# An AdaLN and quantised FFN kernel: an earlier square root, earlier scaled weights, and another chunk order of the down projection

## What was changed

In the first layer, the square root stands ahead of the high half of a part of x instead of behind it; the second block's scaled weights are rounded ahead of the load of the Tanh table (ScalarE), and their low half is taken ahead of the second group's low halves (VectorE). In the down projection, the chunks are multiplied in another order, the work on the pieces is dealt out anew (VectorE quantises eight of twelve, GpSimd widens two and begins after VectorE's last quantised piece), each engine has its own order, and TensorE does nine products to stay warm instead of five before the first.

```diff
--- before.py
+++ after.py
@@ -100,11 +100,16 @@
 
 
 
-    pieces = [(0, 0, 0, "dve", "dve"), (0, 0, 1, "dve", "pool"), (0, 1, None, "act", "act"),
-              (0, 2, None, "dve", "pool"), (0, 3, None, "dve", "dve"), (0, 4, None, "act", "act"),
-              (None, IF, None, "act", "pool"),
-              (1, 0, None, "dve", "dve"), (1, 1, None, "dve", "pool"), (1, 2, None, "act", "act"),
-              (1, 3, None, "dve", "pool"), (1, 4, None, "act", "act")]
+    pieces = [(0, 2, None, "dve", "dve"), (None, IF, None, "dve", "dve"), (0, 0, 0, "act", "act"),
+              (0, 3, None, "act", "dve"), (0, 0, 1, "act", "act"), (0, 4, None, "dve", "act"),
+              (0, 1, None, "act", "act"),
+              (1, 2, None, "dve", "act"), (1, 3, None, "dve", "act"), (1, 0, None, "dve", "pool"),
+              (1, 4, None, "dve", "act"), (1, 1, None, "dve", "pool")]
+    chunks = [[2, IF, 0, 3, 4, 1], [IF, 2, 3, 0, 4, 1]]
+
+    def piece(b, i, h=None):
+
+        return next(q for q in pieces if q[:3] == (b, i, h))
 
     def piece_for(n, i):
 
@@ -494,9 +499,9 @@
             unscaled_hi()
             x0a_hi(0)
             x0a_hi(1)
-            x0b_hi(0)
             act.wait_ge(s2_ready, 1)
             act.activation(col("rt", 0, 4), col("s2", 0, 4), ACT.Sqrt).then_inc(rt_ready, 1)
+            x0b_hi(0)
             x0b_hi(1)
             act.wait_ge(wa1T_ps, 1)
             copy(wa1T[:], blocks(2), wa1T_ready)
@@ -506,8 +511,8 @@
             act.wait_ge(m_ps, 1)
             copy(mh[:], blocks(3), mh_ready)
             x1_hi(1)
+            scaled_hi(1)
             act.activation(col("junk"), ones[:, 0:1], ACT.Tanh)
-            scaled_hi(1)
             mixed_hi(1)
             layer0_out(0)
             mixed_hi(2)
@@ -625,13 +630,28 @@
                 copy(downT[:, :, c * P:(c + 1) * P],
                      ps[:, down_bank[c], :].bitcast(BF16)[:, 0:IC * P].rearrange("p (i n) -> p i n", i=IC), downT_ready)
             act.wait_ge(ih_ready, 1)
-            for q in pieces:
-                if q[3] == "act":
-                    act.activation(piece_of(hi8, hir, q), piece_of(hid, hidr, q), ACT.Copy,
-                                   scale=col("ih")).then_inc(rounded["act"], 1)
-                if q[4] == "act":
-                    act.wait_ge(rounded[q[3]], rounded_upto(q, q[3]))
-                    copy(piece_of(hq, hqr, q), piece_of(hi8, hir, q), hq_ready["act"])
+
+            def quantise(*which):
+                q = piece(*which)
+                act.activation(piece_of(hi8, hir, q), piece_of(hid, hidr, q), ACT.Copy,
+                               scale=col("ih")).then_inc(rounded["act"], 1)
+
+            def widen(*which):
+                q = piece(*which)
+                act.wait_ge(rounded[q[3]], rounded_upto(q, q[3]))
+                copy(piece_of(hq, hqr, q), piece_of(hi8, hir, q), hq_ready["act"])
+
+            quantise(0, 0, 0)
+            quantise(0, 3)
+            widen(0, 0, 0)
+            quantise(0, 0, 1)
+            widen(0, 0, 1)
+            quantise(0, 1)
+            widen(0, 4)
+            widen(0, 1)
+            widen(1, 2)
+            widen(1, 3)
+            widen(1, 4)
 
         @block.vector
         def _(dve):
@@ -723,8 +743,8 @@
             scale_rows(1)
             dve.wait_ge(mh_ready, 1)
             low(flat(ml[:]), ps[:, 3, :], flat(mh[:]), ml_ready)
+            scaled_lo(1)
             mixed_lo(1)
-            scaled_lo(1)
             scale_h0()
             layer0_add(0)
             mixed_lo(2)
@@ -1013,15 +1033,28 @@
                 dve.scalar_tensor_tensor(out=t, in0=ps[:, out_bank(n, c, s), s], scalar=col("dsc", c), in1=t,
                                          op0=ALU.mult, op1=ALU.add).then_inc(yT_ready, 1)
 
-            for q in pieces:
-                if q[3] == "dve":
-                    dve.tensor_scalar(piece_of(hi8, hir, q), piece_of(hid, hidr, q), col("ih"), None,
-                                      ALU.mult).then_inc(rounded["dve"], 1)
-                if q[4] == "dve":
-                    dve.wait_ge(rounded[q[3]], rounded_upto(q, q[3]))
-                    dve.tensor_copy(piece_of(hq, hqr, q), piece_of(hi8, hir, q)).then_inc(hq_ready["dve"], 1)
-                if q == pieces[0]:
-                    link(dve.tensor_scalar(col("dsc", 0, 2), wsc[:, 12:14], col("hs"), None, ALU.mult))
+            def quantise(*which):
+                q = piece(*which)
+                dve.tensor_scalar(piece_of(hi8, hir, q), piece_of(hid, hidr, q), col("ih"), None,
+                                  ALU.mult).then_inc(rounded["dve"], 1)
+
+            def widen(*which):
+                q = piece(*which)
+                dve.wait_ge(rounded[q[3]], rounded_upto(q, q[3]))
+                dve.tensor_copy(piece_of(hq, hqr, q), piece_of(hi8, hir, q)).then_inc(hq_ready["dve"], 1)
+
+            quantise(0, 2)
+            quantise(None, IF)
+            link(dve.tensor_scalar(col("dsc", 0, 2), wsc[:, 12:14], col("hs"), None, ALU.mult))
+            widen(0, 2)
+            widen(None, IF)
+            widen(0, 3)
+            quantise(0, 4)
+            quantise(1, 2)
+            quantise(1, 3)
+            quantise(1, 0)
+            quantise(1, 4)
+            quantise(1, 1)
             for n in range(NH):
                 for c in range(DC):
                     if (n, c) == (NH - 1, DC - 1):
@@ -1111,10 +1144,15 @@
                 pool.tensor_tensor(hidden(u), upc[:, m % 2, :], sil[:, u % 4, :], ALU.mult).then_inc(hid_pool, 1)
             pool.wait_ge(hid_pool, len(POOL_UNITS))
             pool.wait_ge(ih_ready, 1)
-            for q in pieces:
-                if q[4] == "pool":
-                    pool.wait_ge(rounded[q[3]], rounded_upto(q, q[3]))
-                    pool.tensor_copy(piece_of(hq, hqr, q), piece_of(hi8, hir, q)).then_inc(hq_ready["pool"], 1)
+
+            def widen(*which):
+                q = piece(*which)
+                pool.wait_ge(rounded[q[3]], rounded_upto(q, q[3]))
+                pool.tensor_copy(piece_of(hq, hqr, q), piece_of(hi8, hir, q)).then_inc(hq_ready["pool"], 1)
+
+            pool.wait_ge(rounded["dve"], sum(q[3] == "dve" for q in pieces))
+            widen(1, 0)
+            widen(1, 1)
 
 
         @block.tensor
@@ -1505,12 +1543,12 @@
             pe.wait_ge(downT_ready, 1)
             pe.wait_ge(hm_ready, NMAX + 1)
             spread_max(col("hm"), HMAX_BANK).then_inc(hmT_ps, 1)
-            keep_warm(WARM_BANK, 5)
+            keep_warm(WARM_BANK, 9)
 
             awaited = set()
 
             def product(n, c, i, s=slice(0, HALF)):
-                first, last = (0, IF) if n < 2 else (IF, IF - 1)
+                first, last = chunks[n // 2][0], chunks[n // 2][-1]
                 dst, w = ps[:, out_bank(n, c, s), s], slice(c * P, (c + 1) * P)
                 ends = dict(start=(i == first), stop=(i == last))
                 q = piece_for(n, i)
@@ -1533,24 +1571,22 @@
 
             pe.wait_ge(downT_ready, DC)
             pe.wait_ge(*up_read(NU - 1))
-            for i in range(IF):
+            for i in chunks[0]:
                 for n in range(2):
                     for c in range(DC):
                         product(n, c, i)
-            for n in range(2):
-                for c in range(DC):
-                    product(n, c, IF)
-                    product_or_first_half(n + 2, c, IF)
-            for i in range(2):
+                        if i == IF:
+                            product_or_first_half(n + 2, c, IF)
+            for i in chunks[1][1:3]:
                 for n in range(2, NH):
                     for c in range(DC):
                         product_or_first_half(n, c, i)
             for n in range(2, NH):
                 for c in range(DC):
-                    for i in range(2, IF):
+                    for i in chunks[1][3:]:
                         product_or_first_half(n, c, i)
             pe.wait_ge(yT_ready, 1)
-            for i in [IF] + list(range(IF)):
+            for i in chunks[1]:
                 product(NH - 1, DC - 1, i, quarter[1])
 
 
```

## The computation

```python
w = scale * weight[:, :, :, 0] * y[:, None, :]
dnorm = jax.lax.rsqrt(jnp.sum(w * w, axis=2, keepdims=True) + 1e-08)
w = w * dnorm
...
def _act_fake_quant(x, clip_factor):
    scale = jax.nn.sigmoid(clip_factor) * jnp.max(jnp.abs(x)) / QMAX
    return jnp.clip(_ste_round(x / scale), -QMAX - 1.0, QMAX) * scale
...
xq = _act_fake_quant(x, clip_x[0])
gate = jnp.einsum('bsh,ih->bsi', xq, _weight_fake_quant(w_gate))
up = jnp.einsum('bsh,ih->bsi', xq, _weight_fake_quant(w_up))
h = _act_fake_quant(jax.nn.silu(gate) * up, clip_down[0])
return jnp.einsum('bsi,hi->bsh', h, _weight_fake_quant(w_down))
```

## Where the time went without the edit

| | |
|---|---|
| median of 3 runs | 211.78 us (211.73 to 211.93) |
| the profiled execution's own time | 212.41 us |
| its span in the profile | 210.6 us |
| PE busy | 200.6 us (95%) |
| DVE busy | 163.1 us (77%) |
| ACT busy | 112.8 us (54%) |
| POOL busy | 95.4 us (45%) |
| granted TensorE clock | 1.0 |

### Profiler output for the unedited kernel

How to read it: one execution, slowest core, us unless ns; L and a number is a source line. 1 busy time by engine, 2 the same in 40 slices (tenths; PEclk the granted TensorE clock), 3 DMA queues, 4 the chain that set the end, 5 groups by cost and what they waited for, 6 DMA issues and landing times.

```text
span 210.6 us, 3671 instructions
## 1 busy us (share of the span) xinstructions
PE 200.6 (95%) x1398; PEld 168.4 (80%) x1402; DVE 163.1 (77%) x335; ACT 112.8 (54%) x180; POOL 95.4 (45%) x103
## 2 busy tenths in 40 slices
PE   7989999999999999999999999999999899989694
PEld 2778898889999999999999999999999554434232
DVE  3386788996689478697696886958679699988995
ACT  5288655661347536173181541905418699973970
POOL 3017314430003518059288294693962009673570
PEclk9999999999999999999999999999999999999999
DMA  5999402910000000000101001000000000000028
GB/s 147 356 396 372 178 2 78 324 39 0 3 0 0 3 0 0 3 2 5 33 3 25 9 2 37 3 12 19 3 0 0 2 3 0 2 0 3 0 85 314
DMA packets 12305, 12.96 MB, mean 62 GB/s; under 512 B 3968, under 2 KB 9600, under 8 KB 12288
## 3 DMA queue, kind: packets, MB, share of 16 engines
q1 hardware_dynamic: 12144, 12.72, 18.1%
q10 hardware_dynamic: 144, 0.01, 0.1%
HBM read 9.91 MB, written 2.10 MB: 57 GB/s over the span
## 4 chain that ended last, share of the span: by engine, by line
PE 70%; DVE 18%; ACT 4%; DMA 3%; issue 2%; SPq 1%; POOL 1%; DVEq 0%; ACTq 0%
PE ps L1141 49%; PE ps L1457 9%; DMA xn<-in_x 3%; PE ps L1310 3%; DVE hi L1018 2%; PE ps L1522 2%; PE ps L1125 2%; PE ps L1362 2%; DVE hmax L975 2%; DVE hq L1022 1%; DVE downT L821 1%; DVE ctl L647 1%; ACT xh L451 1%; PE ps L1275 1%; PE ps L1281 1%
## 5 line engine op out<-in xcount | busy, mean ns | idle before, releaser
L542 ACT ACTIVATE prob<-prob 128x512 f32<-128x512 f32 x32 | 19.8, 620 | 35.4 <-DVE prob L844 35.4
L1141 PE MATMUL ps<-xh,x1h 128*128 128x256 f32 x128 | 37.0, 289 | 0.1
L1089 POOL TENSOR_TENSOR ptl<-prob,pth 128x512 fp32r<-128x512 f32 x16 | 20.3, 1296 | 35.4 <-ACT pth L451 35.4
L1141 PE MATMUL ps<-xh,x1l 128*128 128x256 f32 x128 | 36.1, 282 | 0.0
L1141 PE MATMUL ps<-xl,x1h 128*128 128x256 f32 x128 | 36.1, 282 | 0.0
L1141 PE MATMUL ps<-vh,ptl 128*128 128x258 f32 x112 | 31.6, 282 | 0.0
L821 DVE TENSOR_REDUCE downT<-ps 128x256 f32<-128x1024 f32 x16 | 19.4, 1214 | 10.4 <-PE ps L1141 10.4
L1141 PEld LDWEIGHTS ps<-xh,x1h 128*128 128x128 f32 x128 | 24.4, 190 | 0.6 <-DVE xl L802 0.6
L1141 PEld LDWEIGHTS ps<-xl,x1h 128*128 128x128 f32 x128 | 24.4, 191 | 0.0
L1141 PEld LDWEIGHTS ps<-xh,x1l 128*128 128x128 f32 x128 | 24.4, 191 | 0.0
L1089 POOL TENSOR_TENSOR ptl<-prob,xh 128x512 fp32r<-128x512 f32 x13 | 16.5, 1300 | 17.2 <-ACT xh L451 17.2
(11 more groups left out here) (226 smaller groups left out, 554.9 us busy)
## 6 DMA issues: line engine op xcount, KB each, us to landing
xTs<-in_x_turned SPq DMA_DIRECT2D x4, 512.0 KB, 9.1
result<-x1T SPq DMA_DIRECT2D x7, 256.0 KB, 2.1
xn<-in_x SPq DMA_DIRECT2D x4, 256.0 KB, 5.9
xn<-in_x SPq DMA_DIRECT2D x2, 512.0 KB, 7.7
wdn<-in_L_ffn_w_down SPq DMA_DIRECT2D x1, 704.0 KB, 6.3
wgn<-in_L_ffn_w_gate SPq DMA_DIRECT2D x1, 640.0 KB, 4.5
wun<-in_L_ffn_w_up SPq DMA_DIRECT2D x1, 640.0 KB, 5.4
a<-in_L_ffn_aux_weight SPq DMA_DIRECT2D x2, 256.0 KB, 6.1
```

The costliest lines, as they stand in the source:

```text
L542: act.activation(prob[:, 2 * k:2 * k + 2, :], prob[:, 2 * k:2 * k + 2, :], ACT.Exp, scale=ATT_SCALE).then_inc(p_ready, 1)
L1089: pool.tensor_tensor(ptl[:, g % 2, 2 * k:2 * k + 2, :], prob[:, 2 * k:2 * k + 2, :], pth[g % 2][:, 2 * k:2 * k + 2, :].bitcast(F32), ALU.s ...
L1141: last = pe.matmul(dst, a, b, start=(n == 0), stop=(n == len(passes) - 1))
```

## On the chip

Change in run time: -0.72%.

The changed kernel takes 210.28 us (median of four; 210.11 to 210.84) against 211.75 us for the kernel before (median of four), a ratio of 0.9928 with a 95% interval of 0.9912 to 0.9943: 1.5 us less (1.2 to 1.9). The span of the profiled execution falls from 210.6 to 209.0 us; the granted clock is 1.0 in both.

A forecast was written before the change was run, and what follows sets the result against it. The prediction took the kernel to be bound by TensorE, nearly always busy between waits at the start and the end. Sum: 211.78 - 0.95 (start) - 0.1 (end) = 210.7 us, range 210.0 to 211.5.

The forecast's parts named there:

- the start: First layer: TensorE's idle time ahead of the norm rows and the second block's product shrinks; together about 0.95 us.
- the end: Down projection: worth between -0.2 and +0.3 us, likelier the former; taken as -0.1 us.
- two chains of waits: Start and end of the kernel: in each TensorE runs out of fed data; between them it is nearly always busy.
- The root: Start: square root done near 9.2 us, TensorE's 0.83 us idle ahead of the norm rows goes; 0.5 us carried.
- The scaled weights: Start: made early, their low half no longer keeps the second block's product waiting; its 0.46 us idle time goes.
- Moves all that follows: After the start: the gain of about 0.95 us is kept, since TensorE is nearly always busy until the end.
- the later transfer: Start: ScalarE waits for it until 12.18 us before making the scaled weights' high half, so not all 0.83 us carries.
- VectorE's sum: End: eight quantised pieces at 0.74 us each and three conversions, from 194.33 us, end near 202.5.
- both forecast times: End: GpSimd's two conversions end at 205.0 us at their old mean of 1.24 us, or 204.5 at 0.97 each.
- the even point: End: GpSimd's conversions ending at 204.7 us would be even, with ten products instead of sixteen following, 0.20 us each.
- The other side: End: GpSimd's last conversion or ScalarE's five conversions a microsecond later gives back all of the start: 211.9 us; slower 0.07.

## Afterwards

### Why the prediction was right, and which term was wrong

Forecast were 210.7 us, with 0.95 us from the start and 0.1 from the end; measured are 210.28 us, 1.47 us less than before. The direction held, and so did the picture of two chains of waits. The sum came nearer than its terms: the start was taken too high and the end too low, and that the two errors largely cancel is luck. The main cause is in two parts. The end gives 0.6 us by the trace (0.81, 0.45 to 1.17, when it is changed alone), because TensorE's products no longer wait for GpSimd's conversions, and these no longer run while VectorE quantises. The start gives about 0.6 us (0.59, 0.25 to 0.93, when it is changed alone), mainly because the square root no longer stands behind a copy that waits for a transfer: with the root moved alone it is 0.70 us.

- **The root.** Forecast: TensorE's idle 0.83 us ahead of the norm rows goes, and 0.5 of it carries on. Right: the idle time went, and the root moved alone made the kernel 0.70 us faster (0.42 to 0.98), an interval that holds the 0.5.
- **The scaled weights.** Forecast: the second block's product loses its wait of 0.46 us, and that adds to the root's gain. The wait did go, but the sum didn't hold: the weights moved alone gave 0.51 us (0.25 to 0.76), and root and weights together 0.59 us (0.25 to 0.93), no more than the root alone. The moved low half runs while GpSimd subtracts and took 2.73 us in place of 0.68, so that VectorE's next work, the mixed low halves of the second group, comes later than it does with the root alone (7.6 us behind the copy of the second block's first x in place of 6.8); and behind the product VectorE's list leads, not TensorE. How much the weights add once the root is moved lies below what these intervals resolve.
- **"Moves all that follows."** This held: from VectorE's work near 26 us to its last add it took 180.5 to 180.6 us in the kernel before and with the root moved, the weights moved, or both. What was too high is the 0.95 us itself. With root and weights moved, the chain no longer begins at the copy that the root stood behind but at the later transfer that the prediction named as what holds back the scaled weights' high half. From there to the work at 26 us it takes 14.06 us, against 17.01 from the first copy before; with the two copies 2.06 to 2.38 us apart that leaves an estimated 0.6 to 0.9 us. The difference of the two traces at the rounding scale, 0.83 us, lies in that range, but compares two executions whose transfers landed at different times.
- **The end.** This is the term that was mis-sized: forecast 0.1 us less, measured 0.62 (13.29 to 12.67 us from the rounding scale to the last add; 13.29 to 12.68 with the end changed alone). The step that failed is VectorE's sum: eight quantisations at 0.74 us each and three conversions, done 8.2 us after the scale. It was done after 7.46, because in a row the quantisations follow each other every 0.66 to 0.67 us: the next starts before the one ahead has ended. GpSimd's last conversion ended 9.7 us after the scale, ahead of both forecast times (10.2 and 10.7). The rule behind it, that sixteen products after that conversion become ten and the even point is 10.4 us, gives 0.7 us at 9.7, which is close. In part that is luck too: GpSimd is no longer on the chain, and with its wait removed, so that its last conversion ended 9.34 us after the scale, TensorE's 35 products on end took 7.18 us as against 7.19. In the new order TensorE's own products set the end.
- **Why the end pays.** In the kernel before TensorE began its 53 products 1.09 us after the scale and needed 12.18 us, with waits for GpSimd's conversions in between, the longest 1.11 us; now it begins after 2.43 and needs 10.22. And the two engines held each other up: VectorE's conversion of a 128x1024 piece beside GpSimd's took 1.41 us, and 0.69 without; GpSimd's took 1.51 beside VectorE's work and 1.04 alone. With GpSimd's wait for VectorE's last piece removed, one quantisation of VectorE took 1.53 us in place of 0.75, its adds began 0.78 us later, and the stretch was 13.24 us: 0.57 of the gain was gone. With one conversion moved from VectorE to GpSimd, VectorE had less to do and was done 0.24 us later. So in the new order holding GpSimd back is not a cost but what most of the gain hangs on; what it would be worth in the old order was not tried. The Trainium skill, "SBUF — State Buffer", § SBUF: two separate sides, says that VectorE and GpSimd share a pair of ports: whichever starts first, a GpSimd instruction or a VectorE instruction that runs in a two-port mode or has two inputs in SBUF, keeps it for its whole instruction while the other is blocked. The runs agree: with GpSimd's wait removed, the conversion that it took at 199.70 ended at 201.10, and the quantisation begun at 200.1 ended 0.54 us behind it.
- **The other side.** The forecast danger, GpSimd's or ScalarE's last conversion a microsecond late and the time at 211.9, did not come about: a weight load of TensorE waited 0.28 us for GpSimd's last conversion, and the products ran on.
- **Not shown.** The parts of the new down projection (the chunk order, the dealing out of the pieces, the order of each engine) were not taken apart, except for GpSimd's wait and one conversion; and that these two cost time is read from one trace each, since as times their intervals overlap with that of the changed kernel. The four more products that keep TensorE warm were not tried by themselves; the granted clock was 1.00 in every stretch of the end, with five and with nine.

### What to carry to other kernels

Take the pace of a row of instructions from their starts, not from the duration of one. Before giving GpSimd a share of VectorE's work, look in the trace at how long either takes beside the other: a share that runs at the same time can cost VectorE more than it takes off it, and a wait that keeps them apart can be the gain. Where a start hangs on transfers, look in the chain of waits for the transfer that each kernel begins at, which need not be the same one, and compare from there on, since landings move from one execution to the next.

### What was not expected of the hardware

- The landing of one 256 KB transfer of x at the start moved by over a microsecond between eight executions of nearly the same program: the copy behind it began at 9.30, 9.53, 9.65, 9.71, 9.81, 9.96, 10.10 and 10.45 us.
- A held-up instruction shows no idle time in front of it; the wait is in its duration (2.73 us for a subtraction of 0.68). VectorE's subtractions that read PSUM did not suffer: two took 1.28 us at 14.31 in the changed kernel, beside GpSimd's subtractions (14.47 to 19.24), the same as two behind them at 19.71.
